# Summing four attention samples on VectorE before the transposes, with q and the attention weights in PSUM

### What does this kernel compute?

```python
x = x + _L0_conv_ref(_gn(x), L0_conv_weights1, L0_conv_weights2)   # DCT, mixing of 64 x 32 modes, DCT
x = x + _L1_conv_ref(_gn(x), Wq, bq, Wk, bk, Wv, bv, Wo, bo)

# _L1_conv_ref, cut
Q, K, V = _conv1x1(x, Wq, bq), _conv1x1(x, Wk, bk), _conv1x1(x, Wv, bv)
off = _conv1x1(Q, Wo, bo).reshape(B, R, 2, H, W)
rx = jnp.clip(gx + off[:, :, 0], 0.0, W - 1).astype(jnp.int32)
ry = jnp.clip(gy + off[:, :, 1], 0.0, H - 1).astype(jnp.int32)
flat = (ry * W + rx).reshape(B, 1, R * H * W)
Kg, Vg = ...                                    # K and V taken at flat: (B, C, R, H, W)
attn = jax.nn.sigmoid(jnp.einsum('bchw,bcrhw->brhw', Q, Kg) / sqrt(C))
out = jnp.einsum('brhw,bcrhw->bchw', attn, Vg)
```

### What was edited?

In `finish`, 16 matmuls with the identity become four transposes, of a tile `ysum` that VectorE now makes from the four samples with one reduction at the end of `attend`. ScalarE copies q of the group into a new PSUM bank, and writes the sigmoid's result to the same bank, so that both wide products of VectorE read one operand from PSUM and one from SBUF. The bank is taken from the preparation's four, and the kv stage goes round two banks where it had four.

```diff
--- before.py
+++ after.py
@@ -204,8 +204,8 @@
         rows = sb("rows", [P, RR, NG, KV])
         prod = sb("prod", [P, NG, C])
         pv = prod
+        ysum = sb("ysum", [P, J, C])
         score = sb("score", [P, NG])
-        attn = sb("attn", [P, NG])
 
         xa = sb("xa", [P, RP, 2, GP])
         T1 = sb("T1", [P, 2, KH, C])
@@ -240,8 +240,11 @@
         ps_qo = [bank("ps_qo0"), bank("ps_qo1")]
         ps_y = bank("ps_y")
         ps_m = bank("ps_m")
-        ps_b = [bank(f"ps_b{i}") for i in range(4)]
+        ps_a = bank("ps_a")
+        ps_b = [bank(f"ps_b{i}") for i in range(3)]
         PM_SUM, PM_GS, PM_MB, PM_W = 0, 4, 64, 128
+        q = ps_a[:, 0:J * C]
+        attn = ps_a[:, J * C:J * C + NG]
 
 
         consts_loaded = sem("consts_loaded")
@@ -258,7 +261,9 @@
         prod_done = sem("prod_done")
         score_ready = sem("score_ready")
         attn_ready = sem("attn_ready")
-        pv_ready = sem("pv_ready")
+        q_staged = sem("q_staged")
+        pv_done = sem("pv_done")
+        y_summed = sem("y_summed")
         y_ready = sem("y_ready")
         out_ready = sem("out_ready")
         out_stored = sems("out_stored", RX)
@@ -420,7 +425,7 @@
                 lead(pool)
                 pool.wait_ge(idx_ready, ready)
 
-                at_least(pool, pv_ready, used)
+                at_least(pool, pv_done, used)
                 for k in range(NG):
                     nc.gpsimd.indirect_dma_start(
                         out=rows[:, u % RR, k, :], out_offset=None, in_=tab[par],
@@ -529,10 +534,10 @@
                 pe.wait_ge(xd_loaded[u % 2], 16 * (SEG // 2 * n + uses(s, u, 2)))
                 for i in range(4):
 
-                    at_least(pe, kv_copied, GROUPS * n + 4 * s + i - 3)
+                    at_least(pe, kv_copied, GROUPS * n + 4 * s + i - 1)
                     px = xd[:, u % 2, i, :].rearrange("c (p j) -> c j p", j=J)
                     for j in range(J):
-                        last = mm_(ps_b[i][:, KV * j:KV * (j + 1)], px[:, j, :], wkv[:, :], start=True, stop=True)
+                        last = mm_(ps_b[i % 2][:, KV * j:KV * (j + 1)], px[:, j, :], wkv[:, :], start=True, stop=True)
                     last.then_inc(kv_ready, 1)
 
             def statistic(f):
@@ -565,12 +570,12 @@
 
             def finish(G, u):
 
-                pe.wait_ge(pv_ready, G + 1)
-                at_least(pe, out_ready, G)
+                summed, written = value(pe, G + 1), value(pe, G)
+                lead(pe)
+                pe.wait_ge(y_summed, summed)
+                at_least(pe, out_ready, written)
                 for j in range(J):
-                    for r in range(R):
-                        last = mm_(ps_y[0:C, P * j:P * (j + 1)], pv[:, R * j + r, :], ident,
-                                   start=(r == 0), stop=(r == R - 1))
+                    last = nc.tensor.transpose(ps_y[0:C, P * j:P * (j + 1)], ysum[:, j, :], ident)
                 last.then_inc(y_ready, 1)
 
             slots(pe, lambda s, u: rowdct(0, s, u), first=True)
@@ -784,16 +789,19 @@
                 v = u % RR
                 for k in range(2):
                     dve.wait_ge(gathered[v][k], 16 * (NG // 2) * uses(G, u, RR))
-                dve.wait_ge(q_copied, G + 1)
-                q = qs[:, v, :].rearrange("p (j c) -> p j c", j=J).unsqueeze(2).broadcast_to([P, J, R, C])
+                dve.wait_ge(q_staged, G + 1)
+                q_px = q.rearrange("p (j c) -> p j c", j=J).unsqueeze(2).broadcast_to([P, J, R, C])
                 v_.tensor_tensor(prod[:, :, :].rearrange("p (j r) c -> p j r c", j=J),
-                                 rows[:, v, :, 0:C].rearrange("p (j r) c -> p j r c", j=J), q, op=ALU.mult)\
+                                 rows[:, v, :, 0:C].rearrange("p (j r) c -> p j r c", j=J), q_px, op=ALU.mult)\
                     .then_inc(prod_done, 1)
                 dve.wait_ge(prod_done, G + 1)
                 v_.tensor_reduce(score[:, :], prod[:, :, :], axis=AX.X, op=ALU.add).then_inc(score_ready, 1)
                 dve.wait_ge(attn_ready, G + 1)
                 v_.tensor_tensor(pv[:, :, :], rows[:, v, :, C:KV],
-                                 attn[:, :].unsqueeze(2).broadcast_to([P, NG, C]), op=ALU.mult).then_inc(pv_ready, 1)
+                                 attn.unsqueeze(2).broadcast_to([P, NG, C]), op=ALU.mult).then_inc(pv_done, 1)
+                dve.wait_ge(pv_done, G + 1)
+                v_.tensor_reduce(ysum[:, :, :], pv[:, :, :].rearrange("p (j r) c -> p j c r", j=J), axis=AX.X, op=ALU.add)\
+                    .then_inc(y_summed, 1)
 
             def finish(G, u):
                 dve.wait_ge(y_ready, G + 1)
@@ -939,7 +947,7 @@
                 at_least(act, kv_stored[u % 2], 16 * (SEG // 2 * n + uses(s, u, 2) - 1))
                 for i in range(4):
                     act.wait_ge(kv_ready, GROUPS * n + 4 * s + i + 1)
-                    copy(kvs[:, u % 2, i, :], ps_b[i][:, :]).then_inc(kv_copied, 1)
+                    copy(kvs[:, u % 2, i, :], ps_b[i % 2][:, :]).then_inc(kv_copied, 1)
                 act.wait_ge(kv_copied, GROUPS * n + 4 * s + 4)
                 act.dma_start(tab_v[par][bass.ds(4 * s, 4), :, :].rearrange("g p f -> p g f"), kvs[:, u % 2, :, :])\
                     .then_inc(kv_stored[u % 2], 16)
@@ -956,13 +964,16 @@
             def front(G, u):
                 act.wait_ge(qo_ready, G + 1)
                 act.wait_ge(pos_step, 7 * G + 2)
-                at_least(act, prod_done, G - RR + 1)
+                at_least(act, q_staged, G - RR + 1)
                 copy(qs[:, u % RR, :].rearrange("p (j c) -> p j c", j=J),
                      ps_qo[u % 2][:, 0:QO * J].rearrange("p (j q) -> p j q", j=J)[:, :, 0:C]).then_inc(q_copied, 1)
 
-            def attend(G):
+            def attend(G, u):
+                act.wait_ge(q_copied, G + 1)
+                at_least(act, pv_done, G)
+                copy(q, qs[:, u % RR, :]).then_inc(q_staged, 1)
                 act.wait_ge(score_ready, G + 1)
-                nc.scalar.activation(attn[:, :], score[:, :], ACT.Sigmoid, scale=float(C) ** -0.5)\
+                nc.scalar.activation(attn, score[:, :], ACT.Sigmoid, scale=float(C) ** -0.5)\
                     .then_inc(attn_ready, 1)
 
             slots(act, lambda s, u: keep_rowdct(0, s, u), first=True)
@@ -995,7 +1006,7 @@
                     if prepare:
                         prepare()
                     if not isinstance(G, int) or G >= 1:
-                        attend(G - 1)
+                        attend(G - 1, (u - 1) % TURN)
 
                 if isinstance(b, int) and b == B - 1:
                     slots(act, lambda s, u: main(G0 + s, u, None, not (isinstance(s, int) and s == GROUPS - 1)),
@@ -1027,7 +1038,7 @@
                 slots(act, slot_d)
 
             batches(act, batch)
-            attend(B * GROUPS - 1)
+            attend(B * GROUPS - 1, TURN - 1)
 
 
 _INS = ["x", "L0_conv_weights1", "L0_conv_weights2", "L1_conv_Wq", "L1_conv_bq", "L1_conv_Wk", "L1_conv_bk",
```

### Where does the old version spend its time?

How to read it: one execution, slowest core, us unless ns; L and a number is a source line. 1 busy time by engine, 2 the same in 40 slices (tenths; PEclk the granted TensorE clock), 3 DMA queues, 4 the chain that set the end, 5 groups by cost and what they waited for, 6 DMA issues and landing times.

```text
span 27395.4 us, 234538 instructions
## 1 busy us (share of the span) xinstructions
PE 13597.0 (50%) x74886; PEld 12850.0 (47%) x74886; DVE 7387.3 (27%) x14578; ACT 1884.8 (7%) x5491; POOL 16678.6 (61%) x16388
## 2 busy tenths in 40 slices
PE   9455464544645445454554545545455454543333
PEld 8454354544535445354454534545355453543333
DVE  2222322223222222223222222222322223222222
ACT  1000010000100001000000000000010000100000
POOL 0566666655666566656666666665666666666666
PEclk8666666566665666666666666666666666666666
DMA  7343332433324333243333533334333343322222
GB/s 174 91 86 85 94 112 75 84 85 95 110 73 87 86 96 107 76 85 87 103 100 77 89 85 101 95 77 85 89 104 95 78 86 88 106 80 54 54 54 53
DMA packets 2122967, 2425.95 MB, mean 89 GB/s; under 512 B 1368592, under 2 KB 1368592, under 8 KB 2122384
## 3 DMA queue, kind: packets, MB, share of 16 engines
q1 hardware_dynamic: 1426064, 940.34, 16.7%
q0 software_dynamic: 524288, 1074.79, 15.3%
q10 hardware_dynamic: 172032, 402.69, 3.9%
HBM read 1879.67 MB, written 536.87 MB: 88 GB/s over the span
## 4 chain that ended last, share of the span: by engine, by line
another core or an unknown queue 38%; PE 23%; issue 22%; DVE 11%; POOL 1%; ACT 1%; DVEq 1%; ACTq 0%; DMA 0%; POOLq 0%
PE ps_y L572 11%; PE ps_b L480 6%; PE ps_b L535 4%; DVE score L793 2%; DVE prod L789 2%; PE ps_qo L563 2%; DVE prod L795 1%; POOL rows L425 1%; DVE bn L670 1%; DVE xg L801 1%; DVE x1o L697 1%; ACT kvs L863 1%; ACT attn L965 0%; PE ps_b L467 0%
## 5 line engine op out<-in xcount | busy, mean ns | idle before, releaser
L425 POOL DMA_INDIRECT rows<-kv_rows,idx x16384 | 16678.4, 1018 | 10694.4 <-issue 9930.2
L572 PE MATMUL ps_y<-cst,prod 128*64 128x128 f32 x32768 | 5973.4, 365 | 7782.1 <-DVE prod L795 5199.7
L572 PEld LDWEIGHTS ps_y<-cst,prod 128*64 128x64 f32 x32768 | 5675.1, 196 | 8005.3 <-issue 5127.0
L801 DVE TENSOR_TENSOR xg<-ps_y,xg 64x512 f32<-64x512 f32 x1024 | 1088.1, 1063 | 6686.0 <-remote 5390.3
L480 PE MATMUL ps_b<-xds,wm 128*64 128x2 f32 x16384 | 1969.6, 244 | 1778.1 <-issue 1775.5
L480 PEld LDWEIGHTS ps_b<-xds,wm 128*64 128x64 f32 x16384 | 1937.3, 201 | 1850.5 <-issue 1830.4
L563 PE MATMUL ps_qo<-wqo,xg 65*128 65x72 f32 x8192 | 2185.9, 411 | 1165.8 <-issue 1156.1
L563 PEld LDWEIGHTS ps_qo<-wqo,xg 65*128 65x128 f32 x8192 | 2057.3, 326 | 1328.1 <-issue 1321.7
L795 DVE TENSOR_TENSOR prod<-rows,attn 128x1024 f32<-128x1024 f32 x1024 | 1256.0, 1227 | 4443.8 <-ACT attn L965 3058.6
L535 PE MATMUL ps_b<-wkv,xd 65*128 65x128 f32 x8192 | 2105.6, 420 | 669.4 <-issue 663.9
L535 PEld LDWEIGHTS ps_b<-wkv,xd 65*128 65x128 f32 x8192 | 1975.8, 328 | 737.2 <-issue 735.3
(11 more groups left out here) (73 smaller groups left out, 3785.3 us busy)
## 6 DMA issues: line engine op xcount, KB each, us to landing
xa<-in_x SPq DMA_DIRECT2D x512, 512.0 KB
wm<-in_L_conv_weights SPq DMA_DIRECT2D x256, 1024.0 KB
kv_rows<-kvs ACTq DMA_DIRECT2D x256, 1024.0 KB
rows<-kv_rows,idx POOLq DMA_INDIRECT x16384
x<-x1o ACTq DMA_DIRECT2D x256, 512.0 KB
xg<-x SPq DMA_DIRECT2D x1024, 128.0 KB
xd<-x SPq DMA_DIRECT2D x256, 512.0 KB
out_x<-xg SPq DMA_DIRECT2D x1024, 128.0 KB
```

The source lines that it names most:

```text
L425: nc.gpsimd.indirect_dma_start(out=rows[:, u % RR, k, :], out_offset=None, in_=tab[par], in_offset=bass.IndirectOffsetOnAxis(ap=idx[:, u % ...
L572: last = mm_(ps_y[0:C, P * j:P * (j + 1)], pv[:, R * j + r, :], ident, start=(r == 0), stop=(r == R - 1))
L801: v_.tensor_tensor(x1_px, ps_y[0:C, :].rearrange("c (j p) -> c j p", j=J), x1_px, op=ALU.add)\
```

### How fast was the old version?

| | |
|---|---|
| time, median of 3 | 21,711.12 us (21,701.64 to 21,713.94) |
| span of the profiled execution | 27,395.4 us |
| GpSimd busy | 16,678.6 us (61%) |
| TensorE matmuls busy | 13,597.0 us (50%) |
| VectorE busy | 7,387.3 us (27%) |
| ScalarE busy | 1,884.8 us (7%) |
| DMA | 2,425.95 MB, mean 89 GB/s |

### What did the forecast say?

The prediction took GpSimd's gather stream as the bound, 21,080 of 21,711 us. From gain estimates of 631 us (residual) and 1,278 us (all holds) it took about 930 us off: 20,780 us, range 20,350 to 21,300 us.

### Faster or slower?

Change in run time: -2.2%.

The changed kernel takes 21,238.72 us (median of 4, 21,237.33 to 21,239.5) against 21,709.72 us before (median of 4): a ratio of 0.9784, with a 95% interval of 0.9773 to 0.9796, or 471 us less. The recorded execution after has a span of 21,237.4 us, so here the trace shows the execution as it is timed, without the long stalls of the trace before.

What follows compares the result with a forecast made beforehand.

Steps and rivals of the forecast that it cites:

- the gather stream bounds the kernel: GpSimd's 16,384 gathers at 1.24 us, plus 764 us before the first, make 21,080 us, 97% of the measured 21,711 us.
- the added VectorE sum costs nothing: One VectorE sum, near 1,220 ns, lies beside the gather stream, against a period of about 20 us a group.
- the main case against the forecast: VectorE's chain bounds the unprofiled execution; the sum adds 1,249 us, giving 22,960 us; slower by over 0.2% had chance 0.06.
- The two banks of the kv stage: Two banks in the kv stage should cost nothing that the gathers don't cover.
- The size of the gain: About 930 us off the time, between estimates of 631 and 1,278 us; faster by over 0.2% had chance 0.90.
- The lower one, 631 us: Smaller estimate of the gain: the residual after gathers without a hold, 21,711 − 21,080 = 631 us.
- The upper one, 1,278 us: Larger estimate of the gain: all holds on GpSimd's gathers, (1,018 − 940) ns × 16,384, or 1.25 us a group.
- a hold under the output addition would remain: Part of a hold stays: the 2.87 us gather was held before the product began, under the output addition, which remains.

### Why was the prediction right, and where it was off?

The main cause, as the runs show it: the gathers on GpSimd set the time, and VectorE's two wide products held them as long as both of their inputs were in SBUF. With one input in PSUM no gather that starts under them is held; a gather takes 944 ns, and one starts every 1.2484 us from the first to the last. With the PSUM operands alone, and the 16 matmuls kept, the kernel took 21,241.73 us, the same as the full change (21,238.72 us); with the sum and the four transposes alone, and q and weights in SBUF, it took 21,721.21 us, no better than the kernel before beside it (21,695.03 us). The Trainium skill has the rule in SBUF — State Buffer, section "Who interferes with whom": a VectorE instruction with two SBUF inputs contends with a GpSimd instruction that reads SBUF, and one with at most one SBUF input, outside the two-port modes, doesn't. The traces agree: held gathers ended 0.81 to 0.83 us after such a product's end, and under the same products with a PSUM operand none of 1,929 gathers was held.

**That the gather stream bounds the kernel was right**, although the recorded execution before had a span 5.7 ms above the time and GpSimd at 61%. After the change gathers, gaps and the first wait make up 21,222.5 of 21,237.4 us.

**That the added VectorE sum costs nothing was right, at the wrong size.** It was put at 1,220 ns by the like reduction, and took 1,885 ns. Taking it out and putting the matmuls back left the time where it was, so the main case against the forecast, that VectorE's chain bounds the kernel and the sum adds 1,249 us to it, has fallen too. The two banks of the kv stage cost nothing that the stream shows: after the change no gap between gathers exceeds 0.3 us, and the first gather waits 768.0 us where it waited 764.2.

**The size of the gain was wrong.** The forecast took 930 us, between 631 and 1,278 us; it was 471 us, so the time came out 459 us above the forecast. The gain lies below both estimates. The time fell inside the range only because the range went on to 21,300 us, a gain of 411 us, for which no reason was given: that part was luck. Both estimates were mis-sized:

- The lower one, 631 us, was what is left of the time when unheld gathers and the first wait are taken off. It used 1.24 us a gather, rounded down; 1.2484 us adds 138 us, and the first wait and the end of the program another 19 us. 631 − 157 = 474 us is left, which is nothing else than the time before less the span after, and so must come out near the gain. But the trace before could have given nearly as much: two gathers with 13 between them start there at 6,073.92 and 6,091.40 us, 1.2486 us a piece, and 16,384 × 1.2486 + 764 = 21,221 us leaves 490 us. Over 16,384 instructions 8 ns matter, and starts that lie far apart give them.
- The upper one, 1,278 us, was the sum of holds in the recorded execution, and that execution met the stream otherwise than a timed one. In it VectorE ran late: it stood 149 us in all ahead of the product with q, 0.15 us a group, so the product mostly followed the output addition directly. 686 us of its holds came from gathers that started under that addition. In the kernel with the sum and transposes alone, recorded without such stalls, VectorE stood 10,368 us ahead of this product, 10 us a group, and the holds were 487 us. For the timed executions of the kernel before there is no trace; that their holds were some 470 us is inferred from the time.

The rows behind these two points are the two gathers in the trace before,

```profile
6073.92 0.94 POOL L425 DMA_INDIRECT rows<-kv_rows,idx  x1 [1.08 <-issue]
...
6091.40 0.94 POOL L425 DMA_INDIRECT rows<-kv_rows,idx  x1 [0.30 <-issue]
```

the product with q on the page before (busy us, mean ns | idle ahead of it),

```profile
L789 DVE TENSOR_TENSOR prod<-rows,qs 128x1024 f32<-128x1024 f32 x1024 | 1238.5, 1210 | 148.9 <-DMA rows<-kv_rows,idx 144.0
```

and the same product in the kernel with the sum and transposes alone:

```profile
L794 DVE TENSOR_TENSOR prod<-rows,qs 128x1024 f32<-128x1024 f32 x1024 | 1256.1, 1227 | 10367.7 <-DMA rows<-kv_rows,idx 5334.9
```

**That a hold under the output addition would remain was wrong.** This is the addition of the attention's result to x1. The 2.87 us gather was put down to the addition at first and to the product with q after it. The addition has one input in PSUM and holds nothing: after the change 839 gathers started under it, none held. All held ones before had the product directly behind the addition, and ended 0.81 to 0.83 us after the product.

Near halfway between the two estimates was a poor point: the lower one came from the timed runs, the upper one from a recorded execution that was visibly not a timed one. The point belonged at the lower one.

### What carries over to other kernels?

Where GpSimd's indirect DMAs are the stream that bounds a kernel, look at how long one takes while VectorE works, and give each wide two-input VectorE operation beside it an input from PSUM; here a copy of 0.40 us a group on ScalarE, which is busy for 10% of the span, and a sigmoid written to another place were worth 2.2%. Size such a gain from the time, as instructions × their undisturbed period, read over many of them, and not from the sum of the delays in a recorded execution whose span is far above the time. Work that is taken off an engine beside the stream, here 12 matmuls a group, is worth nothing by itself.

### What was unexpected in the hardware?

- A product can hold a gather before the product itself starts, and the runs show it only where the product directly follows the output addition. Before the change, 612 gathers started up to 0.94 us ahead of a product with q that had the output addition directly in front of it, and 505 were held, to 0.82 us after the product's end. With the sum and the transposes alone VectorE was idle in front of this product; 951 gathers started in the same stretch ahead of it, and none was held. Why the operation in front matters is not shown.
- The hold depends on tenths of a microsecond. A product of 1.23 us fits between two gathers that start 1.25 us apart and then holds neither, as the run with q alone in SBUF shows; so moving other work moves the holds. With q alone back in SBUF the kernel took 203 us more than the full change, with the weights alone 418 us more, and with both only 482 us more: the mean hold under the product with the weights was 0.44 us where it alone read SBUF, and 0.24 us where both did.
- The reduction over the four samples took 1,885 ns and the one to scores 1,220 ns, over the same 1,024 inputs on each partition; the former reads its inputs 64 elements apart and writes 256 results, the latter reads them in a row and writes 16. The products took 1,210 and 1,227 ns from SBUF alone and 1,221 ns each with a PSUM operand.
- The granted TensorE clock averaged 0.512 after the change, with TensorE busy for 41% of the span (the lower level, 1.2 GHz, in nearly all slices), and 0.656 with the matmuls kept and TensorE busy for 61%. The time was the same, as TensorE is off the path.
